# One block for preparation and states, with part of the softplus and delta times u on GpSimd, and new orders on every engine

### Which function is being tuned?

```python
xz = hidden_states @ W_in.T                      # 2048 x 1024
proj, gate = jnp.split(xz, 2, axis=-1)
u = silu(causal_conv4(proj) + conv_b)            # 512 channels
dt_lr, Bp, Cp = split(u @ W_x.T)                 # 16 + 16 + 16
delta = jax.nn.softplus(dt_lr @ W_dt.T + dt_bias)
A = -jnp.exp(A_log)                              # 512 x 16
h = exp(delta_t * A) * h + delta_t * B_t * u_t   # scan over 2048 positions
y = (sum over the 16 states of h * C + D_skip * u) * silu(gate)
x = layernorm(x + y @ W_out.T)
x = layernorm(x + attention(x, ctx))             # 16 heads, 1601 keys, bias by position
x = layernorm(x + gated_step(x))                 # tanh and sigmoid gates
```

### What does the change do?

The block of `prepare` is gone: it returns its five engine programs, and `middle` calls them at the head of its own, with waits on single semaphores in place of the end of the block. Pieces 1 to 4 leave their step sizes where e was (the home of duT) and the running sums go to S, so the sums no longer overwrite what they read, and the core's piece is added up later. The subtraction of the rounding correction (`less`), the product with u (`weighted_u`) and all of the core's own rounding go from VectorE to GpSimd; so do the own sum and product in `middle`. The two convolution buffers take the corrections by turns. Each engine's order is new, in smaller steps: the projection of piece 1 comes ahead of that of piece 0, the transposes are spread among the key parts, and the copies of duT are spread over ScalarE and VectorE, two of them behind the first tiles. The loads of small arrays come earlier, and the mask's ahead of the last x piece.

```diff
         def lost_of(c):
-            return own["du"][:] if c == 0 else conv[1][:]
+            return own["du"][:] if c == 0 else conv[c % 2][:]
...
+        HALVES = ((1, 0), (1, 1), (0, 0), (0, 1)) + tuple((c, half) for c in (2, 3, 4) for half in range(2))
...
-                def rounding(c):
-
-                    lost, at = lost_of(c), ROUNDS.index(c)
...
-                    dve.tensor_scalar(lost, e_of(c), 1.0, None, ALU.add).then_inc(s["one_plus"], 1)
...
-                    dve.scalar_tensor_tensor(lost, lost, -1.0, e_of(c), ALU.add, ALU.subtract).then_inc(s["lost"], 1)
...
-                    dve.tensor_tensor(delta_of(c), delta_of(c), lost, ALU.subtract).then_inc(s["less_done"], 1)
-
-                def deltas(c):
...
-                    dve.tensor_tensor(delta_of(c), delta_of(c), e_of(c), ALU.add).then_inc(s["delta_done"], 1)
-                    dve.wait_ge(s["delta_done"], at + 1)
-                    to = own["du"][:] if c == 0 else tensor_u(c)
-                    dve.tensor_tensor(to, delta_of(c), tensor_u(c), ALU.mult).then_inc(s["du_done"], 1)
...
+            def own_rounded():
+
+                pool.wait_ge(s["exp_done"], ROUNDS.index(0) + 1)
+                pool.tensor_scalar(own["du"][:], own["y"][:], 1.0, 1.0, ALU.add, ALU.subtract).then_inc(
+                    s["own_rounded"], 1)
...
+            def less(c):
+
+                pool.wait_ge(s["z_out"], z_outs(c))
+                pool.wait_ge(s["lost"], c)
+                pool.tensor_tensor(delta_of(c), delta_of(c), lost_of(c), ALU.subtract).then_inc(s["less_done"], 1)
+
+            def weighted_u(c):
+
+                pool.wait_ge(s["delta_done"], c)
+                pool.tensor_tensor(tensor_u(c), e_of(c), tensor_u(c), ALU.mult).then_inc(s["du_done"], 1)
+
+            own_rounded()
+            less(1)
+            own_lost()
+            own_less()
+            less(2)
+            weighted_u(1)
+            weighted_u(2)
+            less(3)
+            less(4)
+            weighted_u(3)
+            weighted_u(4)
...
+            def deltas(c):
+
+                dve.wait_ge(s["ln_done"], c)
+                dve.wait_ge(s["less_done"], c)
+                dve.tensor_tensor(e_of(c), delta_of(c), e_of(c), ALU.add).then_inc(s["delta_done"], 1)
...
+            convolve(4, 0)
+            rounded(1)
+            lost(1)
+            convolve(4, 1)
+            rounded(2)
+            lost(2)
+            deltas(1)
+            dve.wait_ge(s["x_zero"], 3)
+            sums(1, (0, 1))
+            deltas(2)
+            sums(1, (2, 3))
+            rounded(3)
+            sums(2, (0,))
+            lost(3)
+            sums(2, (1,))
+            spread_b()
+            sums(2, (2,))
+            rounded(4)
+            sums(2, (3,))
+            lost(4)
+            deltas(3)
+            sums(3, (0, 1, 2))
+            deltas(4)
+            sums(3, (3,))
+            sums(4, (0, 1))
+            late_duT(dve, (7,))
+            sums(4, (2,))
+            late_duT(dve, (8,))
+            sums(4, (3,))
+            late_duT(dve, (9, 10, 11))
...
+            u_out(4, 1)
+            z_relu(3, 0)
+            logarithm(1)
+            xdbc_out(4)
+            logarithm(2)
...
+            keys_part(7, 2)
+            first_decays(0, (1, 2, 3))
+            first_decays(1, (0, 1, 2, 3))
+            second_decays((0, 1, 2, 3))
...
+                part["gpsimd"](pool)
+                pool.wait_ge(pre["own_rounded"], 3)
+                pool.wait_ge(pre["ln_done"], PC + 1)
+                pool.tensor_tensor(ssm["delta"][:], ssm["delta"][:], y[:], ALU.add).then_inc(s["own_delta"], 1)
+                pool.wait_ge(s["own_delta"], 1)
+                pool.tensor_tensor(ssm["du"][:], ssm["delta"][:], ssm["u"][:], ALU.mult).then_inc(s["own_du"], 1)
...
                 for p in range(ALL):
+                    if 2 * p + 2 > pre["early"] and p < PAIRS:
+                        dve.wait_ge(pre["T_out_late"], 2 * p + 2 - pre["early"])
                     weigh(p)
+                    if p in LATE_AFTER:
+                        part["late_duT"](dve, LATE_AFTER[p])
...
-                    if p == 1:
-                        dve.tensor_tensor(ssm["delta"][:], ssm["delta"][:], y[:], ALU.add).then_inc(s["own_delta"], 1)
-                        dve.wait_ge(s["own_delta"], 1)
-                        dve.tensor_tensor(ssm["du"][:], ssm["delta"][:], ssm["u"][:], ALU.mult).then_inc(
-                            s["own_du"], 1)
```

More of the change, by code:

```diff
@@ new lines, in tensor_part, with bank, inproj, keys @@
+        def tensor_part(pe):
+            def bank(use):
+                r = uses.index(use)
+                if r >= RB:
+                    pe.wait_ge(*freed(uses[r - RB]))
+                return ring_ps[r % RB]
+            def inproj(kind, c, ms=range(DB)):
+                n, w, mine, lo = ch[c]
+                if mine:
+                    pe.wait_ge(xl0, 16)
+                else:
+                    pe.wait_ge(xl[(c - 1) % 2], 16 * ((c - 1) // 2 + 1))
+                if kind == "gate":
+                    pe.wait_ge(gwl, 16)
+                first, cols = (0, n) if kind == "in" else (HALO, w)
+                for m in ms:
+                    out = bank((kind, c, m))
+                    if kind == "in" and c == 0:
+                        pe.wait_ge(xwl[min(m, 1)], 16)
+                    col = (m if kind == "in" else DB + m) * P
+                    for k in range(DK):
+                        x = xT_own[:, k, first:first + cols] if mine else xT[:, (c - 1) % 2, k, first:first + cols]
+                        mm = pe.matmul(out[:, 0:cols], w_in[:, k, col:col + P], x, start=(k == 0),
+                                       stop=(k == DK - 1))
+                    mm.then_inc(s["inproj_done"], 1)
+            def keys(i):
+                m, n = k_units[i]
+                lo, w = CUTS[n]
+                pe.wait_ge(kl[n], 16)
+                out = bank(("k", 0, i))
+                for k in range(DK):
+                    mm = pe.matmul(out[:, 0:w], wk[:, k, m * P:(m + 1) * P], keep["ctx"][:, k, lo:lo + w],
+                                   start=(k == 0), stop=(k == DK - 1))
+                mm.then_inc(s["k_done"], 1)
+            def keys_less(i, j):
+                w = CUTS[k_units[i][1]][1]
+                pe.wait_ge(s[f"k{j + 1}_done"], i + 1)
+                pe.matmul(bank_of(("k", 0, i))[:, 0:w], minus[:], kpart[:, i % KB, j, 0:w], start=False, stop=True,
+                          skip_group_check=True).then_inc(s[f"less{j + 1}_done"], 1)
+            def x_proj(c):
+                w = ch[c][1]
+                if c:
+                    pe.wait_ge(s["xdbc_out"], c)
+                    halves = [(range(DB // 2), 0), (range(DB // 2, DB), X2)]
+                else:
+                    pe.wait_ge(s["x_zero"], 2)
+                    halves = [(range(DB), 0)]
+                pe.wait_ge(s["u_done"], 2 * (c + 1))
+                for i in range(len(halves[0][0])):
+                    for ks, row in halves:
+                        mm = pe.matmul(x_ps[row:row + NX, 0:w], w_x[:, ks[i], :], tensor_u(c)[:, ks[i], :],
+                                       start=(i == 0), stop=(i == len(ks) - 1), skip_group_check=True)
+                mm.then_inc(s["xdbc_done"], 1)
+            def z_proj(c, half):
+                w, at = ch[c][1], HALVES.index((c, half))
+                pe.wait_ge(s["xdbc_out"], c + 1)
+                if at:
+                    pe.wait_ge(s["z_out"], 2 * at)
+                rows = NX + 1 if c == 0 else XR
+                for j in range(2):
+                    m = 2 * half + j
+                    mm = pe.matmul(z_ps[:, j, 0:w], w_dt[0:rows, m * P:(m + 1) * P], xdbc[0:rows, columns(c)],
+                                   start=True, stop=True)
+                mm.then_inc(s["z_done"], 1)
+            def rows_of_b(c):
@@ new lines, in tensor_part @@
+            inproj("in", 0, (0, 1, 2, 3))
+            inproj("in", 1, (0, 1, 2))
+            pe.wait_ge(wxl, 16)
+            x_proj(0)
+            inproj("in", 1, (3,))
+            inproj("in", 2, (0, 1, 2, 3))
+            inproj("gate", 0, (0,))
+            x_proj(1)
+            inproj("gate", 0, (1,))
+            pe.wait_ge(wdl, 48)
+            z_proj(1, 0)
+            inproj("gate", 0, (2, 3))
+            inproj("in", 3, (0,))
+            z_proj(1, 1)
+            inproj("in", 3, (1,))
@@ new lines, in tensor_part @@
+            x_proj(2)
+            inproj("in", 3, (2,))
+            z_proj(0, 0)
+            inproj("in", 3, (3,))
+            z_proj(0, 1)
+            inproj("in", 4, (0, 1))
+            z_proj(2, 0)
+            inproj("in", 4, (2,))
+            pe.wait_ge(kwl, 16)
+            pe.wait_ge(s["minus_set"], 1)
+            keys(0)
+            z_proj(2, 1)
+            x_proj(3)
+            inproj("in", 4, (3,))
+            keys_less(0, 0)
+            keys(1)
+            z_proj(3, 0)
@@ new lines, in tensor_part @@
```

(272 more changed lines are left out.)

583 lines of the change are left out of this document (168 added, 415 removed).

### Where does the old version spend its time?

How to read it: one execution, slowest core, us unless ns; L and a number is a source line. 1 busy time by engine, 2 the same in 40 slices (tenths; PEclk the granted TensorE clock), 3 DMA queues, 4 the chain that set the end, 5 groups by cost and what they waited for, 6 DMA issues and landing times.

```text
span 460.8 us, 7017 instructions; the slowest of 8 cores (458.3 to 460.8 us)
## 1 busy us (share of the span) xinstructions
PE 400.8 (87%) x2678; PEld 242.3 (53%) x2681; DVE 373.9 (81%) x441; ACT 308.6 (67%) x462; POOL 126.8 (28%) x91
## 2 busy tenths in 40 slices
PE   4999977756499999999999999999759899988895
PEld 3554322344466656666666665588414444444454
DVE  2989689999798999999999999993698968752334
ACT  2556897588776979797979788613114576776623
POOL 0010000000067466666666666700000081000000
PEclk9999989858699999999999999999976999998959
DMA  7694302044362002011120100991409861000000
GB/s 172 180 219 122 85 0 68 1 66 47 32 86 65 1 3 46 8 39 20 29 24 24 48 0 9 201 190 27 97 0 124 107 192 56 2 2 0 1 0 26
DMA packets 19856, 27.90 MB, mean 61 GB/s; under 512 B 7109, under 2 KB 14613, under 8 KB 19414
## 3 DMA queue, kind: packets, MB, share of 16 engines
q1 hardware_dynamic: 17486, 23.72, 26.5%
q0 software_dynamic: 1136, 3.58, 2.9%
q10 hardware_dynamic: 1200, 0.14, 0.2%
HBM read 23.28 MB, written 4.12 MB: 59 GB/s over the span
## 4 chain that ended last, share of the span: by engine, by line
PE 37%; DVE 17%; issue 12%; ACT 2%; POOL 2%; DMA 1%; SPq 0%; DVEq 0%; ACTq 0%; POOLq 0%
PE tiled_ps L1212 9%; DVE weighted L1484 7%; PE pv_ps L1332 6%; DVE half L1522 5%; PE exp_ps L1301 5%; PE sum_ps L1228 4%; PE max_ps L1277 4%; PE out_ps L1249 3%; DVE h L1504 3%; PE h_ps L1242 1%; PE gate_ps L1396 1%; ACT PT L1112 1%; PE max_ps L1321 1%; DMA scratch_qd<-qpart 1%; POOL hC L1152 1%
## 5 line engine op out<-in xcount | busy, mean ns | idle before, releaser
L1484 DVE TENSOR_TENSOR weighted<-tiled_ps,duT 128x1024 f32<-128x1024 f32 x112 | 129.8, 1209 | 8.9 <-PE tiled_ps L1212 6.4
L1212 PEld LDWEIGHTS tiled_ps<-ident,decay 128*128 128x128 f32 x888 | 98.3, 143 | 51.0 <-ACT decay L1070 32.3
L1070 ACT ACTIVATE decay<-S,A 128x896 f32<-128x896 f32 x120 | 114.7, 1034 | 5.3 <-PEq L191 2.7
L1212 PE MATMUL tiled_ps<-ident,decay 128*128 128x128 f32 x888 | 112.5, 279 | 3.8 <-PEq L191 3.6
L1112 ACT ACTIVATE PT<-exp_ps 128x512 f32<-128x512 f32 (+1 forms) x104 | 55.7, 599 | 42.1 <-PE exp_ps L1301 42.1
L1522 DVE TENSOR_REDUCE half<-max_ps 128x1 f32<-128x802 f32 x64 | 60.2, 985 | 15.9 <-PE max_ps L1277 15.4
L1228 PE MATMUL sum_ps<-weighted,Bm 128*2 128x512 f32 x448 | 58.3, 592 | 4.4 <-DVE weighted L1484 4.4
L1504 DVE TENSOR_TENSOR_SCAN h<-dA,dBu 128x514 f32<-128x514 f32 x32 | 44.4, 1389 | 1.0
L1152 POOL TENSOR_TENSOR hC<-h,C_spread 128x512 f32<-128x512 f32 x26 | 30.9, 1189 | 51.3 <-DVE h L1504 51.3
L1277 PE MATMUL max_ps<-Kg,Qg 99*128 99x401 bf16 x128 | 35.9, 368 | 9.7 <-DVE half L1522 5.6
L1143 POOL TENSOR_TENSOR dBu<-du_own,B_spread 128x1024 f32<-128x1024 f32 x16 | 38.3, 2394 | 5.2 <-DMA B_spread<-scratch_bcd 5.2
(11 more groups left out here) (197 smaller groups left out, 514.3 us busy)
## 6 DMA issues: line engine op xcount, KB each, us to landing
Kg<-scratch_kd SPq DMA_DIRECT2D x24, 200.1 KB
scratch_kd<-kpart SPq DMA_DIRECT2D x6, 384.0 KB, 7.3
B_spread<-scratch_bcd SPq DMA_DIRECT2D x8, 256.0 KB, 6.3
xT<-in_xT_before SPq DMA_DIRECT2D x4, 451.0 KB, 7.5
C_spread<-scratch_bcd SPq DMA_DIRECT2D x7, 256.0 KB, 5.0
mask_first<-in_mask SPq DMA_DIRECT2D x1, 1601.0 KB, 15.4
ctx<-in_ctxT SPq DMA_DIRECT2D x3, 512.0 KB, 9.7
pos_all<-in_kpos SPq DMA_DIRECT2D x1, 800.5 KB, 8.1
```

The lines of the kernel that those rows point to most:

```text
L1070: act.activation(E[:, q % EB, d, :], S[:, d, p * SW:(p + 1) * SW], ACT.Exp, scale=A[:, d, n:n + 1]).then_inc(s["exp_done"], 1)
L1212: mm = pe.transpose(tiled[p % TB][:, j, d * P:(d + 1) * P], E[:, (SPANS * n + b * SPANS // NB) % EB, d, at:at + P], keep["ident"][:])
L1484: dve.tensor_tensor(W[:, p % WB], tiled[p % TB][:], duT[:, 2 * i:2 * i + 2, :], ALU.mult).then_inc(s["mult_done"], 1)
```

### How long did it take before?

| | |
|---|---|
| measured time, median of 3 | 462.38 us |
| span of the profiled execution, slowest core | 460.8 us |
| first multiplication of a decay tile (`weigh`) starts | 124.22 us |
| VectorE busy in 70 to 80, 80 to 90, 100 to 110, 110 to 120 us | 9.83, 9.93, 9.93, 10.00 us |
| ScalarE busy in the same stretches | 7.83, 5.68, 7.24, 9.97 us |
| TensorE busy in the same stretches | 7.04, 6.91, 6.94, 4.95 us |
| GpSimd busy in 40 to 120 us | 0 us |
| TensorE, VectorE, ScalarE busy in 200 to 250 us | 48.53, 48.77, 43.82 us |
| own delta and own du on VectorE behind the first tiles | 1.22 and 1.23 us |
| granted TensorE clock, 90 to 100 and 100 to 110 us | 0.67, 0.61 |

### What happened to the run time?

Change in run time: +2.1%.

The changed kernel takes 473.19 us (median of 4) where the kernel before takes 462.11 us beside it (median of 4): 1.0206 times as long, 95% interval 1.0158 to 1.0253. So it is slower; whether by over 2% the interval leaves open. One of the four runs before fell in a slower state (480.55 us), and the ratio is of fast runs alone; the quotient of the two medians, 1.0240, lies within its interval. 446 us had been forecast.

A forecast was written before the change was run, and what follows sets the result against it. VectorE came closest to saturation before; after the change ScalarE was to limit, with the first tile near 108 us instead of 124.2. That 16 us, block's gap included, gave 462.4 - 16 = 446 us, range 439 to 454.

The forecast's parts named there:

- The price of the move: Subtractions, products with u and own operations on idle GpSimd: estimated 4.2 us per 1792 elements, about 40 us in all.
- 19.3 us less work on VectorE before the first tile: VectorE before the first decay tile: 16.2 us of subtractions and products plus 3.1 us of own rounding would leave it.
- Earlier projections to give the first step sizes at about 68 us: Start of the step sizes: earlier projections would bring the addition behind ScalarE's logarithm from 72.60 to about 68 us.
- ScalarE as the limit: From first step sizes to first tile: ScalarE's about 42 us would set the pace, first tile near 108 instead of 124.2.
- not 33: VectorE from about 68 us to the first tile: about 33 us of additions, sums, roundings and copies.
- The other side: Chains across ScalarE, GpSimd, TensorE stall, table loads add: only the block's gap won, 460 us, or 464; no separate chance.
- The block's gap of about 2.4 us: At the joined block: removing its gap of about 2.4 us, included in the 16 us saving.

### Why was the prediction wrong?

**The main cause.** Work was moved off VectorE to an idle GpSimd, and GpSimd's new instructions on SBUF tiles held up VectorE's scans, whose inputs lay in SBUF as well. The 16 running-sum scans, 17.0 us together in the kernel before, took 46.2 us in the changed one, 29 us more, against 19.3 us of arithmetic that left VectorE ahead of the first tile. The difference is 9.9 us. About 1.5 us of copies of duT moved behind the first tile, which leaves 8.4 us more of busy time on VectorE ahead of it; with 3.1 us more of idle time the first tile comes 11.45 us later, and the kernel takes 473.19 against 462.11 us. Three runs show it. With nothing but one input of ten scans moved from SBUF to PSUM, those ten fell to 1.13 us each beside the same GpSimd work and the kernel took 461.83 us, at the same granted clock (0.50 in 100 to 120 us). With the subtractions and products put back on VectorE, and the new block and orders kept, it took 460.06 us. And four products that nobody needs, put on the idle GpSimd of the kernel before, took it from 463.04 to 473.26 us.

The Trainium skill ("SBUF — State Buffer", "Who interferes with whom") says that a VectorE instruction with two SBUF inputs contends with a GpSimd instruction that reads SBUF. The Trainium skill ("SBUF — State Buffer", "Summary: rules for kernel authors") says of such a pair that "the second one to issue **fully blocks** until the first finishes". The traces agree: scans of 1.13 us lasted up to 4.87 us beside GpSimd, and a GpSimd subtraction of 3.68 us lasted 5.48 us behind a two-input addition. All ten long scans of the profiled execution ended 0.94 to 0.96 us behind a GpSimd instruction, and so did the four in the kernel before with added products, where a product cost VectorE only 2.87 us. Whether it is GpSimd's reads or its writes that hold the scans, no run separates, as every moved instruction does both.

**The price of the move: 2.39 us per 1024 elements on GpSimd, about 40 us in all, "on an engine idle until then".** This is the step that failed. What GpSimd's work does to VectorE was priced at nothing, and it cost 29 us of longer scans. The price on GpSimd itself was near: 3.68 us measured for 1792 elements undisturbed against 4.2 estimated, but 4.4 to 5.5 us for the seven beside VectorE, 46.4 us for these eight and the own rounding's three. The row used for the price came from the states stage, where GpSimd runs beside multiplications that read a PSUM tile; they had a median of 1.21 us before and after. The trace of before held the hint: the core's own scans, with two SBUF inputs, had a median of 1281 ns and a maximum of 2786 ns, the long one beside GpSimd's product with the gate (min, median and max):

```profile
L1504 DVE TENSOR_TENSOR_SCAN h<-dA,dBu x32: 1256/1281/2786, 154.6 to 308.2; 128x514 f32<-128x514 f32 x32
```

**19.3 us less work on VectorE before the first tile.** Right as a count of what moved. In the kernel with the subtractions and products back on VectorE 16.2 us of it are there again, and its first tile still stands at 120.36 us, 15.3 us ahead of the changed kernel's.

**Earlier projections to give the first step sizes at about 68 us.** Wrong by 4.6 us. The addition started at 72.59 us, before 72.60. The projection of piece 1 did come earlier (ScalarE's exponential of it began at 42.21 us, before at 56.86), but ScalarE now loads a table five times between 37 and 70 us, where it did so twice before, at 1.28 us each, and its first logarithm began at 70.85 us, before 67.82. VectorE, in its own order, waited 2.94 and 1.41 us for ScalarE's parts of piece 4 and was not free until 72.51 us either. Which of the two orders would have to change was not tried.

**ScalarE as the limit, with 42 us of work, the first tile near 108 us and 446 us in all.** Not so in the changed kernel, where VectorE is full from 80 to 130 us. With the subtractions and products left out it was half right: the first tile came at 113.39 us and the kernel took 451.91 us. ScalarE's work was sized well: it was busy for 41.7 us between 66.5 us, where its table load for the first logarithm had stood before, and the first tile (counted from the 68 us of the first step sizes, the 42 us would have given 110 and not 108). The first addition came 4.1 us late (72.08 us), VectorE had 35 us of work from there and not 33, and 5.9 us of its time lay in waits for ScalarE and TensorE. So even free of the contention the sum was 6 us too low.

**The other side.** Stalls of in-order chains were named as the way to 460 or 464 us. Such stalls exist, as just said, but they are not what made the kernel slower. 473 us lay above every path that was named, and a kernel slower by over 2% had been given a chance of 0.03.

**The block and the orders.** The block's gap of about 2.4 us was counted inside the 16 us. The kernel with the subtractions and products back on VectorE keeps the joined block, the orders and the core's own rounding on GpSimd (3.1 us off VectorE), and is 0.9924 of the kernel before, about 3.5 us. These were not tried apart, so how much of it is the block's is not shown.

### What carries over to other kernels?

Before moving work to GpSimd, list what VectorE runs at that time and where its inputs lie. In these runs VectorE instructions with a PSUM input kept their pace beside GpSimd instructions on SBUF tiles (a PSUM multiplication 1.21 us, a scan 1.13 us), and those with SBUF operands alone (scans, additions, a rounding) did not finish until a GpSimd instruction that ran already had. So look first for a place beside the former, or for an input that can be taken from PSUM; that brought the kernel from 473.2 to 461.8 us here, back to the time before the change and not below it. Compare the minimum and maximum duration of equal instructions in the trace: where the one is twice the other, look for contention that a mean hides.

### What did the runs show of the hardware that had not been expected?

- A 128x448 scan with both inputs in SBUF took 1.12 us alone and up to 4.87 us beside GpSimd products; in a run where ten of the scans had a single PSUM column, spread over the scan, as one input, all ten took 1.12 to 1.15 us.
- A held scan ended 0.94 to 0.96 us behind the GpSimd instruction beside it, in 14 of 14 cases of two kernels (the ten long scans of the changed one, and four beside the products added to the kernel before), whether the GpSimd instruction lasted 2.7 or 5.5 us.
- The rounding, `tensor_scalar` with one SBUF input and output, 128x1792, took 1.06 us alone and 2.87 us beside a GpSimd subtraction. The Trainium skill ("SBUF — State Buffer", "Who interferes with whom") lists `tensor_scalar` among the operations that can enter a mode with two ports and can then contend with GpSimd. The row agrees in that it was held up.
- A GpSimd `tensor_scalar` with two operations on 128x1024 took 3.64 us, a `tensor_tensor` of the same size 2.37 us.
- Taking an instruction out of the contention moves it: with the ten scans freed by their PSUM input (17.9 us), an addition and a rounding met GpSimd instead and lost 5.6 us.
